# An adaLN attention and expert block: three score pairs and one preparation bank in PSUM, expansions by SBUF-to-SBUF transfers

## The edit

PSUM's eight banks are dealt out anew: S has three pairs where it had two, and R one bank where it had three. The prologue uses the third pair's two banks as preparation banks, and so do the last four pieces and the results of the experts. QA and KA are filled by transfers: each of the four products of a part of q with a part of k is one transfer for QA and one for KA, of 32 rows of 2 KB, into every fourth row; only the first quad of batch 0 is still expanded by matmuls and copies. The transfers stand in SyncE's queue between the weight loads. The pieces of preparation are dealt out to other steps, one or two to a step, and now stand before the value matmuls; there are 22 filler matmuls in the steps where there were 42, and the value sum joins the logits' bank. VectorE's and GpSimd's orders follow.

```diff
-    PROJ_STEPS = (0, 2, 2, 1)
-    H2T_STEPS = (0, 6, 6, 3)
-    LOGIT_STEPS = (0, 8, 8, 5)
-    RANK_STEPS = (0, 14, 11, 7)
-    TURN_W_STEPS = (0, 13, 11, 8)
-    HEAT_STEPS = (5, 6, 7, 8, 9, 10, 11, 12, 14)
-    HEAT_LAST = (1, 2, 3, 4, 5, 6, 7, 8, 9, 10, 11, 12, 13, 14, 15)
+    QKV_STEPS = ((2, 3, 4, 5), (0, 2, 3, 4), (0, 2, 3, 4))
+    H_STEP, HN_STEP, H1_STEP, HN1_STEP = 13, 15, 0, 1
+    GATE_STEPS, CSUM0_STEP = (6, 5, 5, 5), 7
+    GT_STEP, TURN_STEPS = 8, ((10, 11), (9, 10), (9, 10))
+    PROJ_STEP = 1
+    H2T_STEPS = (0, 7, 7, 4)
+    LOGIT_STEPS = (0, 8, 8, 6)
+    RANK_STEPS = (0, 12, 12, 8)
+    TURN_W_STEPS = (0, 11, 11, 7)
+    HEAT_STEPS = ((8, 9, 12, 14), (6, 11, 14), (6, 11, 13, 14), (2, 3, 5, 7, 9, 10, 11, 12, 13, 14, 15))
     LAST_CENTER, LAST_NORM, LAST_TURN, LAST_LOGIT, LAST_RANK = 0, 1, 2, 3, 5
-    FIRST_STEPS = (1, 4, 5)
     MODS_FIRST = 4
+    SPAIRS = 3
+    TERMS = 4
     NG = 2 * HEADS
     PROJ = 3 * D + NG
...
-        S = ctx.enter_context(nc.psum_tensor("S", [P, 2, 2, 512], F32))
+        S = ctx.enter_context(nc.psum_tensor("S", [P, SPAIRS, 2, 512], F32))
         AV = ctx.enter_context(nc.psum_tensor("AV", [P, 512], F32))
-        R = ctx.enter_context(nc.psum_tensor("R", [P, 3, 512], F32))
+        R = ctx.enter_context(nc.psum_tensor("R", [P, 512], F32))
...
-        operand_uses(0, 0)
+        use("q", 0, 0)
+        use("k", 0, 0)
+        FIRST = len(order)
+
+        def csum_key(b):
+            return ("logit", b - 1) if b else ("csum", 0)
+
+        def pieces(b, s):
+
+            if b + 1 < B and s in QKV_STEPS[b]:
+                yield "qkv", b + 1, QKV_STEPS[b].index(s)
+            if b == 0 and s == H1_STEP:
+                yield "h", 1
+            if b == 0 and s == HN1_STEP:
+                yield "hn", 1
+            if b >= 1 and s == PROJ_STEP:
+                yield "wo", b - 1
+            if s == GATE_STEPS[b]:
+                yield "gate", b
+            if b == 0 and s == CSUM0_STEP:
+                yield "csum", 0
+            if b >= 1 and s == H2T_STEPS[b]:
+                yield "h2T", b - 1
+            if b >= 1 and s == LOGIT_STEPS[b]:
+                yield "logit", b - 1
+            if b + 1 < B and s in TURN_STEPS[b]:
+                yield ("qT", "kT")[TURN_STEPS[b].index(s)], b + 1
+            if b >= 1 and s == RANK_STEPS[b]:
+                yield "rank", b - 1
+            if b + 2 < B and s == H_STEP:
+                yield "h", b + 2
+            if b + 2 < B and s == HN_STEP:
+                yield "hn", b + 2
+
...
-                    operand_uses(b + 1, OPERAND_STEPS.index(s))
+                for key in pieces(b, s):
+                    use(*key)
         use("wo", B - 1)
         use("h2T", B - 1)
         use("logit", B - 1)
         use("rank", B - 1)
+        LAST = len(order) - 4
+
+        def bank_number(n):
+            return 1 if n >= LAST else n % 3 if n < FIRST else 0
+
         def ring_bank(*key):
-            return 0 if key in order[-4:] else USE[key] % 3
+            return (R[:], S[:, SPAIRS - 1, 0], S[:, SPAIRS - 1, 1])[bank_number(USE[key])]
+
+        def use_before(*key):
+
+            n = USE[key]
+            for m in range(n - 1, -1, -1):
+                if bank_number(m) == bank_number(n):
+                    return order[m]
+            return None
...
+            def expand(b, i):
+
+                sp.wait_ge(hi_ready, 2 * (b + 1))
+                sp.wait_ge(*freed("kT", b))
+                if b >= 1:
+                    sp.wait_ge(scores_ready, 2 * (STEPS * (b - 1) + TT * (i + 1)))
+                rows = slice(32 * i, 32 * i + 32)
+                for term in range(TERMS):
+                    q, k = (qkT_hi, qkT_lo)[term // 2], (qkT_hi, qkT_lo)[term % 2]
+                    sp.dma_start(QA[term::TERMS, i].bitcast(F32), q[rows, 0].bitcast(F32)).then_inc(expanded[i], 16)
+                    sp.dma_start(KA[term::TERMS, i].bitcast(F32), k[rows, 1].bitcast(F32)).then_inc(expanded[i], 16)
+
+            load_weights(0)
+            load_weights(1)
+            for i in range(1, QUADS):
+                expand(0, i)
+            for b in range(B - 1):
+                n = NW // B * b
+                for m in (2, 3, 4):
+                    load_weights(n + m)
+                for i in range(QUADS):
+                    expand(b + 1, i)
+                load_weights(n + 5)
+            load_weights(NW - 2)
+            load_weights(NW - 1)
+
...
-
-                for a, name in enumerate(("qT", "kT")):
-                    r = full(name, b)
-                    if b >= 1:
-                        act.wait_ge(ring_full, USE[("k", b - 1, QUADS - 1)] + 1)
-                    if b == 0:
-                        act.wait_ge(spread_ready, 1)
-                    a_hi = qkT_hi[:, a]
-                    nc.scalar.activation(a_hi, r[:], ACT.Copy).then_inc(hi_ready, 1)
+                return ring_bank(*key)
+
+            def turned_qk(b, a):
+
+                r = full(("qT", "kT")[a], b)
+                if b >= 1:
+                    for i in range(QUADS):
...
                 more = b + 1 < B
                 for s in range(STEPS):
...
+                        turned_qk(b + 1, TURN_STEPS[b].index(s))
                     for pr in range(2):
...
                         if n >= 4:
                             act.wait_ge(av_done, (n - 4) // 2 + 1)
-                        a.activation(tanh[:, n % 4], S[:, pr], ACT.Tanh, bias=-THRESHOLD * SHARPNESS,
+                        a.activation(tanh[:, n % 4], S[:, n % SPAIRS], ACT.Tanh, bias=-THRESHOLD * SHARPNESS,
                                      scale=SHARPNESS).then_inc(tanh_ready, 1)
-                    if b == 0 and s in FIRST_STEPS:
-                        operand(0, 1 + FIRST_STEPS.index(s))
-                    if s == GATE_STEP and more:
+                    if s == GT_STEP and more:
                         gates(b + 1)
-                    if s == TURN_STEP and more:
-                        turned_qk(b + 1)
-                    if s in OPERAND_STEPS and more:
-                        operand(b + 1, OPERAND_STEPS.index(s))
                     if b >= 1 and s == TURN_W_STEPS[b]:
...
@@ -940,13 +978,12 @@
             def prep_gqt(b):
                 r = full("gate", b)
                 v.tensor_copy(GQT[:], r[:]).then_inc(ring_free, 1)
-                r = full("csum", b)
+
+            def first_sum():
+                r = full("csum", 0)
                 v.tensor_copy(Cs[:], r[:, 0:1]).then_inc(ring_free, 1)
...
             def post_logit(b):
                 r = full("logit", b)
-                v.tensor_tensor(lg[:, TT * b:TT * (b + 1)], r[:, 0:TT * E].rearrange("p (t e) -> p t e", e=E),
-                                bsb[:].unsqueeze(1).to_broadcast([P, TT, E]), ALU.add).then_inc(ring_free, 1)
+                last = v.tensor_tensor(lg[:, TT * b:TT * (b + 1)], r[:, 0:TT * E].rearrange("p (t e) -> p t e", e=E),
+                                       bsb[:].unsqueeze(1).to_broadcast([P, TT, E]), ALU.add)
+                if b + 1 < B:
+                    dve.wait_ge(fused_ready, b + 1)
+                    last = v.tensor_copy(Cs[:], r[:, TT * E:TT * E + 1])
+                last.then_inc(ring_free, 1)
...
             for i in range(QUADS - 1):
                 value_operand(1, i)
             value_sums(1)
-            prep_operands(1, 1)
+            norms_hn(2)
             weights(3)
-            for i in range(2, QUADS):
-                prep_operands(1, i)
+            prep_xnT(2)
             for b in range(1, B - 1):
                 n = NW // B * b
                 fuse(b - 1)
-                prep_hT(b + 1)
-                prep_xnT(b + 1)
+                prep_qkv(b + 1, 0)
                 value_operand(b, QUADS - 1)
-                prep_qkv(b + 1, 0)
-                weights(n)
                 post_x1(b - 1)
                 prep_qkv(b + 1, 1)
                 post_center(b - 1)
                 prep_qkv(b + 1, 2)
                 post_norm(b - 1)
                 prep_qkv(b + 1, 3)
-                weights(n + 1)
+                weights(n)
                 prep_gqt(b)
                 prep_rn(b + 1)
                 prep_dots(b + 1)
                 post_h2(b - 1)
+                weights(n + 1)
+                prep_gates(b + 1)
+                post_logit(b - 1)
+                choose(b - 1)
+                prep_lo(b + 1)
                 if b + 2 < B:
                     norms_center(b + 2)
-                weights(n + 2)
-                prep_gates(b + 1)
-                post_logit(b - 1)
-                prep_lo(b + 1)
-                choose(b - 1)
+                ranks(b - 1)
                 if b + 2 < B:
                     norms_h(b + 2)
                     norms_h_stats(b + 2)
-                else:
-                    ranks(b - 1)
-                    addresses(b - 1)
-                    row_weights(b - 1)
-                prep_operands(b + 1, 0)
-                if b + 2 < B:
```

(215 more changed lines are left out.)

11 lines of the change are left out of this document (removed).

## The program it belongs to

```
x = attn_x                                   # (B=4, T=512, D=128), 16 heads of 8
sa, ca, ga, sb, cb, gb = silu(c) @ wmod      # per batch; ga, gb pushed away from 0
h = layernorm(x) * (1 + ca) + sa
xn = layernorm(h) * gamma + beta
q, k = l2norm(xn @ w_q), l2norm(xn @ w_k)    # per head
v = h @ w_v
res = 0.5 + 0.5 * tanh((q . k - 0.27) * 15)  # per head, 512 x 512
res *= gate_q[:, None] * gate_k[None, :]     # 0.25 + 0.75 * sigmoid(q . g_q), (k . g_k)
x = x + ga * ((res @ v) @ w_o + b_o)
h = layernorm(x) * (1 + cb) + sb
x = x + gb * moe(h)                          # 8 experts, top 2, F = 344, silu(g) * u, down
```

## Baseline

| | before |
|---|---|
| median of 3 runs | 305.69 us (304.75 to 306.14) |
| profiled execution | 304.49 us, span 302.4 us |
| PE busy | 263.9 us (87%) |
| DVE busy | 199.1 us (66%) |
| ACT busy | 187.7 us (62%) |
| POOL busy | 137.3 us (45%) |
| chain that ended last | PE 62%, DVE 19%, ACT 7%, issue 7%, DMA 2% |
| granted TensorE clock, mean | 0.974 |

### Its profile

The page is one execution under the profiler, slowest core; times in us unless marked ns, Lnnn a source line. Parts: engine busy times, 40 slices in busy tenths (PEclk is TensorE's granted clock), DMA queues, the critical chain, the costliest instruction groups (busy, mean ns, idle before and its releaser), DMA issues.

```text
span 302.4 us, 6181 instructions
## 1 busy us (share of the span) xinstructions
PE 263.9 (87%) x1788; PEld 161.8 (54%) x1803; DVE 199.1 (66%) x666; ACT 187.7 (62%) x309; POOL 137.3 (45%) x179
## 2 busy tenths in 40 slices
PE   2789799999999999999998999889999999999600
PEld 1364444334544344544333422378899999999500
DVE  7879766975589896886836355197764545545246
ACT  2262587999678998688995689633444554554200
POOL 6210923581154436349774117523677554454500
PEclk9999999999999999999999999999999999999955
DMA  5300063011101001001111001122233332200083
GB/s 120 108 1 0 2 165 96 0 48 50 41 7 47 24 6 57 25 23 34 37 54 57 24 7 50 46 65 72 73 108 94 93 84 66 60 30 37 35 285 140
DMA packets 19928, 17.93 MB, mean 59 GB/s; under 512 B 4233, under 2 KB 16585, under 8 KB 19897
## 3 DMA queue, kind: packets, MB, share of 16 engines
q1 hardware_dynamic: 15656, 11.75, 14.1%
q0 software_dynamic: 2272, 4.72, 4.4%
q10 hardware_dynamic: 1968, 1.07, 1.2%
HBM read 10.75 MB, written 6.78 MB: 58 GB/s over the span
## 4 chain that ended last, share of the span: by engine, by line
PE 62%; DVE 19%; ACT 7%; issue 7%; DMA 2%; POOL 0%; POOLq 0%; DVEq 0%; ACTq 0%
PE AV L1366 13%; PE S L1353 8%; PE R L1504 7%; ACT tanh L721 5%; PE AV L1491 3%; PE R L1336 3%; PE S L1472 3%; PE R L1315 3%; PE R L1301 3%; PE S L1477 2%; PE S L1473 2%; PE S L1474 2%; PE S L1476 2%; PE S L1475 2%; PE R L1491 2%
## 5 line engine op out<-in xcount | busy, mean ns | idle before, releaser
L721 ACT ACTIVATE tanh<-S 128x1024 f32<-128x1024 f32 x128 | 123.4, 1027 | 24.5 <-PE S L1353 23.9
L1366 PE MATMUL AV<-tanh,gvz 128*32 128x512 f32 x512 | 68.4, 605 | 0.3 <-issue 0.3
L1353 PE MATMUL S<-QA,KA 32*128 32x512 f32 x256 | 51.7, 489 | 4.2 <-ACT tanh L721 3.0
L632 POOL DMA_INDIRECT yrows<-proj,qkT x39 | 37.5, 960 | 34.8 <-DVE proj L1273 31.6
L748 ACT ACTIVATE sg<-S 128x344 f32<-128x344 f32 x39 | 17.9, 458 | 42.4 <-PE S L1477 42.4
L1264 DVE SCALAR_TENSOR_TENSOR hid<-sg,qkT,S 128x344 f32<-128x344 f32 x39 | 22.3, 572 | 30.0 <-ACT sg L748 29.7
L558 POOL DMA_INDIRECT xrows<-h2x,addr x32 | 31.3, 980 | 23.0 <-DVE h2x L1028 13.8
L1504 PE MATMUL R<-wd,hidT 128*128 (+1 forms) x234 | 32.6, 275 | 0.0
L1353 PEld LDWEIGHTS S<-QA,KA 32*128 32x128 f32 x256 | 21.6, 181 | 18.3 <-ACT tanh L721 11.8
L485 POOL TENSOR_TENSOR rstd<-ve,mhalf 128x4 f32<-128x4 f32 x12 | 12.5, 1045 | 41.2 <-DVE ve L820 41.1
L1504 PEld LDWEIGHTS R<-wd,hidT 128*128 128x128 f32 (+1 forms) x234 | 29.2, 191 | 0.2 <-issue 0.2
(11 more groups left out here) (200 smaller groups left out, 541.7 us busy)
## 6 DMA issues: line engine op xcount, KB each, us to landing
qkT<-xrows SPq DMA_DIRECT2D x39, 66.0 KB, 1.9
wraw<-in_L_ffn_Wg SPq DMA_DIRECT2D x8, 172.0 KB, 2.4
wraw<-in_L_ffn_Wu SPq DMA_DIRECT2D x8, 172.0 KB, 2.2
xin<-in_L_attn_x SPq DMA_DIRECT2D x4, 256.0 KB, 3.2
wd<-in_L_ffn_Wd SPq DMA_DIRECT2D x8, 128.0 KB
room<-yrows SPq DMA_DIRECT2D x4, 256.0 KB, 4.4
gvz<-yrows ACTq DMA_DIRECT2D x4, 256.0 KB, 5.1
out_x<-xin SPq DMA_DIRECT2D x4, 256.0 KB, 2.0
```

The costliest lines, as they stand in the source:

```text
L632: pool.indirect_dma_start(yrows, bass.IndirectOffsetOnAxis(ap=xg.bitcast(I32)[:, j % XRING, D:D + 1], axis=0), yv[:, j % YRING], None).the ...
L721: a.activation(tanh[:, n % 4], S[:, pr], ACT.Tanh, bias=-THRESHOLD * SHARPNESS, scale=SHARPNESS).then_inc(tanh_ready, 1)
L1353: last = mm(S[:, pr, u], KA[r0:r0 + 32, i, kt * P:(kt + 1) * P], QA[r0:r0 + 32, i, :], start=True, stop=True)
L1366: last = mm(AV[32 * lane:32 * lane + 32, :], gvz[:, kt, i, lane], tanh[:, n % 4, lane % 2], start=s == 0, stop=s == STEPS - 1)
```

## Measured

The edit cost 6.1% of the run time.

| | before | after |
|---|---|---|
| median | 305.91 us (304.75 to 308.43, 4 runs) | 324.63 us (323.12 to 327.37, 4 runs) |
| ratio to before | | 1.061 (95% interval 1.051 to 1.071) |
| span of the profiled execution | 302.4 us | 323.0 us |
| PE, ACT, DVE busy | 263.9, 187.7, 199.1 us | 261.4, 178.8, 190.6 us |
| granted TensorE clock, mean | 0.974 | 0.907 |

The kernel became 6.1% slower. The last fT comes 19.2 us later and the span is 20.6 us longer, so nearly all of the loss lies in attention.

What follows compares the result with a forecast made beforehand. TensorE was taken to bound attention, 162 us, and after the change ScalarE, 128: an ideal gain of 34 us, less 12 of idle time and 4 for a tail, is 18 us, giving 288 us, between 279 and 298.

Steps and rivals of the forecast that it cites:

- that the transfers would not bind: QA and KA transfers in attention: 0.5 MB for a quad takes 3 us, against about 8 us of scores for a quad.
- 12 us of idle time: In attention, 12 us of the ideal 34 us gain left as idle: near-level engines, the single preparation bank, batch starts needing transfers.
- The central sum: Attention falls from 162 us to ScalarE's 128; of the ideal 34 us, 18 remain after 12 idle and 4 for a tail.
- The way to slower: SyncE's queue: first quads 3 us late, 13 or so preparations a batch holding TensorE 1 us or more; about 309 us, chance 0.08.
- TensorE's load, 33 us less: TensorE in attention: 15 expansions worth 25 us and 20 filler matmuls worth 8 us go, leaving 124 us.
- Its starting point: Attention before the change lasts about 162 us, with TensorE busy 97% of it, 157 us.
- The bound did not move to ScalarE: Claimed that attention's bound moves from TensorE, at 124 us, to ScalarE, at 128: 123.4 of tanh and some 5 of small work.

## Looking back

### Why the prediction was wrong

**The main cause of the slower time is the order of SyncE's queue.** The transfers that fill QA and KA stood behind work that waited for GpSimd: a weight load ahead of the first quads of batches 2 and 3, the store of pads ahead of the second quad of batch 0. TensorE stood still each time, for 4.5 to 5.3 us. With the order in that queue alone changed (the first transfers ahead of the pads and the weight loads, and in each batch the held load behind the first quad's transfers) the kernel took 302.3 us instead of 324.6, 0.989 of the kernel before instead of 1.061. The three stops of the score matmuls are 14.6 us of TensorE's waits, and none of them is left in the reordered kernel:

```profile
PE S L1379 <- DMA KA<-qkT: 14.6, 3, 5.3
```

The granted clock fell to half, 1.2 GHz, around the stops. Here is the first of them in the changed kernel, TensorE idle from 44.2 to 48.7 us, and a later stretch with no transfer late (length, PE, PEld, DVE, ACT, POOL, clock, DMA share, GB/s):

```profile
44.00:46.00 2.00, 0.18 (x4) 0.00 (x0) 0.85 (x2) 0.24 (x1) 1.41 (x1) 1.00 0.94 293
...
48.00:50.00 2.00, 1.34 (x5) 0.79 (x6) 0.00 (x0) 0.50 (x1) 0.00 (x0) 0.50 0.41 106
50.00:52.00 2.00, 2.00 (x12) 0.88 (x10) 0.72 (x2) 1.44 (x2) 0.00 (x0) 0.50 0.40 100
52.00:54.00 2.00, 2.00 (x13) 0.62 (x6) 0.12 (x1) 0.22 (x1) 0.91 (x1) 0.50 0.40 100
...
192.00:196.00 4.00, 4.00 (x21) 1.45 (x25) 2.66 (x23) 0.60 (x1) 0.00 (x0) 0.50 0.17 48
```

At half clock four score matmuls take 0.80 us instead of 0.51 and eight value matmuls 1.94 instead of 1.07. These are the windows of attention, first of the changed kernel, then of the kernel with the queue reordered:

```profile
38.00:215.00 177.00, 149.03 (x957) 54.92 (x953) 98.23 (x349) 121.30 (x136) 74.50 (x92) 0.88 0.31 82
```

```profile
38.00:194.00 156.00, 137.39 (x958) 51.00 (x956) 101.27 (x351) 121.21 (x138) 74.65 (x92) 0.97 0.34 90
```

The same work of TensorE covers 149.0 us at 0.88 and 137.4 us at 0.97. So of the 21 us by which the stretch is shorter, TensorE's idle time gives 9.4 (the 14.6 us of stops went, other waits grew) and its busy time 11.6. Most of the 11.6 should be the clock, which no run isolates. Nor do all the slow stretches follow a late transfer. By an estimate from the mean clocks, TensorE ran at half clock for some 42 us of the 177 in the changed kernel and 9 of the 156 in the reordered one; by windows of 2 us, a little over half of the 42 lies at the three stops. The rest came without a late transfer (before 192 to 196 us TensorE had only waited 1.6 us for VectorE), and its cause is open. Missing fillers are not the cause: 41 of them instead of 22 left the changed kernel at 325.8 us. The Trainium skill ("TensorE: Matmul & The Clock Gate", on HAM oscillation) describes a matmul kernel that is throttled anew after each wait for a DMA; this trace agrees for the first stop, with a granted clock of 0.77 from 45 to 60 us, but not for the stretch from 192 to 196 us, which had no wait for a DMA before it.

**Step that failed: that the transfers would not bind, since 0.5 MB for a quad is 3 us at 176 GB/s.** The prediction sized a quad by bytes over a rate, and kept 12 us of idle time for late batch starts, the single bank and two engines nearly level. A quad is eight transfers in one queue, each 0.64 us behind the one before it, so 5.1 us to issue and 2.1 us for one to land. That still fits the 8 us that it gave to a quad's scores, so the rate was not what bound; the start was. The central sum did not follow the queue to see what stood ahead of the first transfer: the wait of 16.8 us for GpSimd ahead of batch 2 ended at 121.06 us, and the first transfer went out at 121.50. The Trainium skill ("DMA: Bandwidth & Descriptors", Issuing engines are not separate DMA queues) says that the time to initiate a DMA is usually small relative to the DMA itself; here it is 0.64 us beside 2.1, and the issue of eight takes longer than the landing of one, so the measurement decides.

**Rival named, size wrong.** The way to slower was named: weight loads that wait for GpSimd stand ahead of the expansions. It was given 3 us at each batch and 1 us for each of 13 pieces at the single bank, 309 us in all, and a chance of 0.08. The stops were 4.5 to 5.3 us, three in all, and the fall of the clock was left out. The waits for VectorE at preparation pieces came to 11 us in the whole of attention, far less than 13 a batch.

**Second step that failed: TensorE's load, 33 us less.** With its transfers on time the kernel still took 302.3 us and not 288, and this term alone was 20 us too large. The 33 us were read off lines: 25 for 15 expansions, 8 for 20 fillers. But matmuls of different groups overlap in time, and what counts is the engine's busy time as a whole. With the transfers, 22 fillers and the queue reordered, but two pairs and three banks as before, TensorE is busy 143.3 us of the same 158 where it was 150.2: 6.8 us less. The third pair with the single bank takes that to 137.4 us. That the lines of the reordered kernel add up to some 30 us less than before (186 to 156) is no support for the 33: 15 of the 30 are the lines of the score matmuls, which cover 34.8 us instead of 50.0, and the prediction did not count them. Its starting point was high as well: it took attention to be 162 us long and TensorE busy for 157 of them; from 38 us to the last fT are 157 us, with 150.2 busy.

**The bound did not move to ScalarE.** Its 128 tanh still take 121.3 us, and with the queue reordered it idles 25.8 us before them, as before (24.5). Of the 16.2 us of copies into QA and of waiting for them nearly all are gone, but 8.2 us are given back in ScalarE's waits at the q and k transposes (0.3 us before), seen in its waits from 38 to 200 us:

```profile
ACT qkT L728 <- PE R L1332: 8.2, 6, 3.8
```

Those copies now stand ahead of the step's tanh in ScalarE's order. And the runs show no clear gain from the third pair with the single bank: with two pairs and three banks the reordered kernel took 303.9 us against 302.3, intervals overlapping. Three pairs save 12.1 us of score time on TensorE and 7.3 us of its waits for a tanh; in the same exchange it waits 14.5 instead of 4.4 us for VectorE at preparation pieces.

So even with its transfers on time the change is worth 1.1% (0.3 to 1.9%), where 18 us or 6% were expected.

**Open.** Fewer and larger transfers for a quad, which would shorten the 5.1 us of issue, were not tried; nor were the transfers on a second queue, nor the clock by itself. The reordered kernel's clock of attention is 0.97 where the kernel before has 1.00, and why is not shown.

### What to carry to other kernels

When work moves from an engine into a DMA queue, follow that queue in its program's order: what stands ahead of the first transfer, on whose semaphore it waits, and how long each issue takes. A load with slack that may block is put behind a transfer without slack, but no further than its own deadline, or the wait comes up elsewhere (8.5 us, when the held load went behind all four quads). Sum what an engine frees over its whole busy time and not over its lines (33 us by lines were 6.8 us of busy time here), and price a stop of TensorE with the half clock that can follow it.

### What the runs showed of the hardware

- A transfer of 32 rows of 2 KB occupies SyncE's queue for mostly 0.59 us, 0.64 us from one to the next; a weight load of 172 KB takes 0.33 to 0.59 us there. In these traces the issue time follows the count of transfers and not their bytes.
- SBUF-to-SBUF transfers of 64 KB, issued eight in a row, landed in 2.1 us (the median of 60 into QA, and of 60 into KA).
- Score matmuls of 32 rows overlap when they are issued together. Two timeline rows of the reordered kernel, of 57 and 62 us, show it: two matmuls take 0.50 us and four take 0.51 us. With two pairs they go out as four less often: the score matmuls cover 48.4 us, and 36.3 with three.

```profile
57.54 0.50 PE L1383 MATMUL S<-QA,KA 32*128 32x512 f32 x2 [0.18 <-ACT tanh L771]
...
62.13 0.51 PE L1383 MATMUL S<-QA,KA 32*128 32x512 f32 x4
```
